# Graph network over a 4096-node adjacency: another order of work in the head, and the first block's x in two transfers

### What does this kernel compute?

```python
def _L0_gnn_ref(x, adj, W1, W2):
    def _gc_layer(x, adj, W):
        support = adj @ x
        return jnp.concatenate([x, support], axis=1) @ W
    h = jax.nn.relu(_gc_layer(x, adj, W1))
    return jax.nn.relu(_gc_layer(h, adj, W2))

def _L1_gnn_ref(cur, incidence_m):
    head = (incidence_m > 0).astype(incidence_m.dtype)
    head = head / jnp.maximum(jnp.sqrt(jnp.sum(head * head, axis=-1, keepdims=True)), 1e-12)
    inc = incidence_m + head
    return (inc @ cur) / jnp.sum(inc, axis=-1, keepdims=True)

h = jnp.maximum(_layernorm(x, axis=-1), 0.0)      # eps 1e-5
x = x + _L0_gnn_ref(h, adj, W1, W2)
h = jnp.maximum(_layernorm(x, axis=-1), 0.0)
x = x + _L1_gnn_ref(h, adj)
```

### What was edited?

Block 0's x comes in two transfers of 64 partitions each, one issued by SyncE and one by ScalarE, in pieces of 4 KB, where there were four of one row tile each, in pieces of 1 KB; the sums of block 0 begin when both halves are there. The norm statistics go block by block for blocks 0 to 3 and in pairs after that. Tile 2 of block 0 is scaled by ScalarE and not by VectorE. The low part of the first weight is made by VectorE and not by GpSimd. In the VectorE program the counts of chunks come later, and in the ScalarE and VectorE programs the splits of chunks 0 to 3 stand at other places.

```diff
--- before.py
+++ after.py
@@ -46,7 +46,7 @@
 LAST_TURN, LAST_SUM, LAST_SQUARE, LAST_NORM = 1, 4, 5, 6
 FINISH = 4
 X_LOADS = NB // 2
-LN_HEAD = 1 + X_LOADS
+LN_HEAD = 2 + X_LOADS
 HEAD_RING = 4
 HEAD_CHUNKS = NC // NB
 
@@ -56,7 +56,7 @@
 
 BY_TILE = 2
 
-SCALED = {0: (1, 2, 3), 1: (1, 3), 2: (1, 3)}
+SCALED = {0: (1, 3), 1: (1, 3), 2: (1, 3)}
 SCALED_ALL = sum(len(tiles) for tiles in SCALED.values())
 
 
@@ -212,7 +212,7 @@
         g_hi_ready = sem("g_hi_ready")
         g_lo_ready = sem("g_lo_ready")
         x_loaded = [sem(f"x_loaded{i}") for i in range(X_LOADS)]
-        x_first = [sem(f"x_first{t}") for t in range(IT)]
+        x_first = [sem(f"x_first{half}") for half in range(2)]
         normed = sem("normed")
         scaled = sem("scaled")
         xblk_loaded = sem("xblk_loaded")
@@ -290,6 +290,10 @@
             bank = (turned[:, 0, :], turned[:, 1, :], main[:, 1, 0, :], main[:, 1, 1, :])[t]
             return bank[:, 0:K * P].rearrange("p (k n) -> p k n", k=K)
 
+        def ln_of(b):
+
+            return b + 1 if b < 4 else b // 2 + 3
+
         def scaled_before(b):
 
             return sum(len(tiles) for a, tiles in SCALED.items() if a < b)
@@ -382,8 +386,7 @@
 
         @block.sync
         def _(sp):
-            for t in range(0, IT, 2):
-                sp.dma_start(x_all[:, 0, t, :], x_rows[0, :, t, :]).then_inc(x_first[t], 16)
+            sp.dma_start(x_all[0:P // 2, 0, :, :], x_rows[0, 0:P // 2, :, :]).then_inc(x_first[0], 16)
             sp.dma_start(w_raw[0], w[W_ORDER[0][0], :, :, :]).then_inc(w_loaded[0], 16)
             sp.dma_start(x_all[:, 1, :, :], x_rows[1, :, :, :]).then_inc(x_loaded[0], 16)
             sp.dma_start(w_raw[1], w[W_ORDER[1][0], :, :, :]).then_inc(w_loaded[1], 16)
@@ -509,11 +512,11 @@
             def split_w(n):
 
                 place = W_ORDER[n][1]
+                pool.wait_ge(w_lo_ready, n)
                 pool.wait_ge(w_hi_ready, n + 1)
                 nc.gpsimd.tensor_tensor(w_of[place][LO], w_raw[n], w_of[place][HI].bitcast(f32), ALU.subtract
                                         ).then_inc(w_lo_ready, 1)
 
-            split_w(0)
             pool.wait_ge(x_loaded[0], 16)
             for n in range(2, 4):
                 pool.dma_start(w_raw[n], w[W_ORDER[n][0], :, :, :]).then_inc(w_loaded[n], 16)
@@ -648,7 +651,7 @@
                 nc.scalar.activation(dest[:, tiles(b), :], source, ACT.Copy).then_inc(g_hi_ready, 1)
 
             def head_norm(b):
-                act.wait_ge(rstd_ready, b // 2 + 2 if b else 1)
+                act.wait_ge(rstd_ready, ln_of(b))
                 for t in range(IT):
                     if t in SCALED.get(b, ()):
                         continue
@@ -786,8 +789,7 @@
                     return
                 nc.scalar.activation(hi_pair(i), pair_at(i), ACT.Copy).then_inc(hi_ready, 2)
 
-            for t in range(1, IT, 2):
-                act.dma_start(x_all[:, 0, t, :], x_rows[0, :, t, :]).then_inc(x_first[t], 16)
+            act.dma_start(x_all[P // 2:P, 0, :, :], x_rows[0, P // 2:P, :, :]).then_inc(x_first[1], 16)
             act.wait_ge(const_step, 2)
             nc.scalar.activation(col_b[:, 0:2], ones[:, :], ACT.Sqrt)
             nc.scalar.activation(ones_r[:, :], ones[:, :], ACT.Copy).then_inc(ones_ready, 1)
@@ -800,22 +802,30 @@
             ln_root(2, OTHER)
             head_g(0)
             head_norm(1)
-            split_chunk(0)
             for t in range(IT):
                 tile_h(1, t)
+            split_chunk(0)
             split_chunk(1)
-            ln_root(3, TWO)
+            ln_root(3, ONE)
             head_g(1)
             head_norm(2)
             split_w(2)
-            for b in range(2, NB):
+            head_h(2)
+            split_chunk(2)
+            ln_root(4, OTHER)
+            split_chunk(3)
+            head_norm(3)
+            head_g(2)
+            for b in range(3, NB):
                 head_h(b)
-                if b + 1 < NB:
+                if 4 <= b < NB - 1:
                     head_norm(b + 1)
                 for c in head_chunks(b - 1):
                     split_chunk(c)
-                if b % 2 == 0 and b + 2 < NB:
-                    ln_root(b // 2 + 3, TWO)
+                if b in (3, 4):
+                    ln_root(b + 2, TWO)
+                if b == 3:
+                    head_norm(4)
                 head_g(b)
             split_w(3)
             for c in head_chunks(NB - 1):
@@ -908,7 +918,7 @@
 
             def scale_x(b):
 
-                dve.wait_ge(rstd_ready, b // 2 + 2 if b else 1)
+                dve.wait_ge(rstd_ready, ln_of(b))
                 for t in SCALED[b]:
                     n = b % 2 * IT + t
                     nc.vector.tensor_scalar(x_all[:, b, t, :], x_all[:, b, t, :], rstd[:, n:n + 1], shift[:, n:n + 1],
@@ -1145,59 +1155,82 @@
                 dve.wait_ge(cols_step, at + 3)
                 nc.vector.reciprocal(rdeg[:, group], col_a[:, group]).then_inc(cols_step, 1)
 
-            def head_chunk(c):
-                count_chunk(c)
-                split_chunk(c)
+            def split_w_first():
+                dve.wait_ge(w_hi_ready, 1)
+                place = w_of[W_ORDER[0][1]]
+                lo_of(place[LO], w_raw[0], place[HI]).then_inc(w_lo_ready, 1)
 
             nc.vector.memset(lo[:, 0, 0:BW].bitcast(f32), 0.0).then_inc(nothing_ready, 1)
+            for half in range(2):
+                dve.wait_ge(x_first[half], 16)
             for t in range(IT):
-                dve.wait_ge(x_first[t], 16)
                 last = ln_sums([x_all[:, 0, t, :]], t)
             ln_stats(last, 1, ONE)
             ln_rstd(1, ONE)
             scale_x(0)
-            dve.wait_ge(x_loaded[0], 16)
-            ln_sums([x_all[:, 1, 0, :]], IT)
+            split_w_first()
             for t in range(IT):
                 tile_h(0, t)
-            ln_stats(ln_sums([x_all[:, 1, t, :] for t in range(1, IT)], IT + 1), 2, OTHER)
+            dve.wait_ge(x_loaded[0], 16)
+            ln_stats(head_sums(1), 2, OTHER)
+            dve.wait_ge(x_loaded[1], 16)
+            ln_sums([x_all[:, 2, 0, :]])
             ln_rstd(2, OTHER)
             scale_x(1)
             head_g(0)
-            dve.wait_ge(x_loaded[1], 16)
-            ln_sums([x_all[:, 2, 0, :]])
             for t in range(IT):
                 tile_h(1, t)
-            ln_sums([x_all[:, 2, t, :] for t in range(1, IT)], 1)
-            ln_stats(head_sums(3), 3, TWO)
+            ln_stats(ln_sums([x_all[:, 2, t, :] for t in range(1, IT)], 1), 3, ONE)
             split_chunk(0)
-            dve.wait_ge(normed, normed_before(2))
-            ln_rstd(3, TWO)
+            dve.wait_ge(normed, normed_before(1))
+            ln_rstd(3, ONE)
             scale_x(2)
             split_chunk(1)
-            count_chunk(0)
+            ln_stats(head_sums(3), 4, OTHER)
             head_g(1)
             head_h(2)
-            count_chunk(1)
-            for b in range(2, NB):
-                chunks = head_chunks(b - 1)
-                stats_now = b % 2 == 0 and b + 2 < NB
-                if b > 2:
-                    head_h(b)
-                for c in chunks[:1]:
-                    head_chunk(c)
-                if stats_now:
-                    dve.wait_ge(x_loaded[b // 2 + 1], 16)
-                    head_sums(b + 2)
-                    ln_stats(head_sums(b + 3), b // 2 + 3, TWO)
-                for c in chunks[1:]:
-                    head_chunk(c)
-                if stats_now:
-                    dve.wait_ge(normed, normed_before(b + 2))
-                    ln_rstd(b // 2 + 3, TWO)
+            dve.wait_ge(normed, normed_before(2))
+            ln_rstd(4, OTHER)
+            split_chunk(2)
+            split_chunk(3)
+            count_chunk(0)
+            head_g(2)
+
+
+            counted = 1
+            for b in range(3, NB):
+                head_h(b)
+                first_chunk, second_chunk = head_chunks(b - 1)
+                if b == 3:
+                    dve.wait_ge(x_loaded[2], 16)
+                    head_sums(4)
+                    ln_stats(head_sums(5), 5, TWO)
+                    count_chunk(1)
+                    dve.wait_ge(normed, normed_before(4))
+                    ln_rstd(5, TWO)
+                split_chunk(first_chunk)
+                count_chunk(counted + (b == 3))
+                if b == 4:
+                    dve.wait_ge(x_loaded[3], 16)
+                    head_sums(6)
+                    ln_stats(head_sums(7), 6, TWO)
+                split_chunk(second_chunk)
+                count_chunk(counted + 1 + (b == 3))
+                if b == 4:
+                    dve.wait_ge(normed, normed_before(6))
+                    ln_rstd(6, TWO)
+                counted += 2 + (b == 3)
+                if b >= NB - 2:
+                    count_chunk(counted)
+                    counted += 1
                 head_g(b)
             for c in head_chunks(NB - 1):
-                head_chunk(c)
+                split_chunk(c)
```

(5 more changed lines are left out.)

### What does the profiler show before the change?

One profiled execution on the slowest core, in us unless ns is written; L12 is line 12 of the kernel. 1 busy time (PEld: TensorE's weight loads), 2 busy tenths in 40 slices (PEclk: granted clock), 3 DMA queues, 4 the chain that ended last, 5 costly groups with the idle time before them and its releaser, 6 DMA issues.

```text
span 1167.4 us, 14968 instructions
## 1 busy us (share of the span) xinstructions
PE 1159.2 (99%) x5375; PEld 964.6 (83%) x5375; DVE 995.2 (85%) x935; ACT 627.2 (54%) x844; POOL 61.7 (5%) x109
## 2 busy tenths in 40 slices
PE   8999999999999999999999999999999999999998
PEld 7888888888888888888888888888888888888887
DVE  8988978878887788888989889887999989989987
ACT  5556656556565643354445544545676666566331
POOL 2000000000000000000000000000000000000000
PEclk9999999999999999999999999999999999999999
DMA  7679989888898869898999998989999999998550
GB/s 288 221 254 323 312 317 331 298 319 292 323 324 312 313 214 311 313 318 318 304 337 301 325 317 314 336 297 358 395 371 373 368 375 357 357 388 313 213 185 36
DMA packets 101160, 359.63 MB, mean 308 GB/s; under 512 B 11168, under 2 KB 12000, under 8 KB 101088
## 3 DMA queue, kind: packets, MB, share of 16 engines
q1 hardware_dynamic: 88032, 312.78, 74.9%
q0 software_dynamic: 12768, 45.65, 10.8%
q10 hardware_dynamic: 288, 0.26, 0.1%
HBM read 303.04 MB, written 55.61 MB: 307 GB/s over the span
## 4 chain that ended last, share of the span: by engine, by line
PE 96%; DVE 2%; issue 0%; ACT 0%; DMA 0%; SPq 0%; DVEq 0%
PE main L1298 31%; PE main L1300 31%; PE main L1299 31%; PE made L1298 1%; PE made L1300 1%; PE made L1299 1%; PE made L1387 1%; DVE stats L878 1%; DVE lo L874 0%; PE turned L1325 0%; DMA x_all<-x_rows 0%; DVE h_head L872 0%; DVE x_all L914 0%; DVE mv L886 0%; DVE g_lo L874 0%
## 5 line engine op out<-in xcount | busy, mean ns | idle before, releaser
L1300 PE MATMUL main<-lo,g_hi 128*128 128x512 f32 x1280 | 498.3, 389 | 0.0
L1298 PE MATMUL main<-hi,g_hi 128*128 128x512 f32 x1196 | 468.1, 391 | 0.5 <-DVE lo L874 0.5
L1299 PE MATMUL main<-hi,g_lo 128*128 128x512 f32 x1196 | 465.5, 389 | 0.0
L767 ACT ACTIVATE hi<-raw 128x1024 fp32r<-128x1024 f32 x256 | 270.4, 1059 | 275.1 <-PE main L1300 221.3
L874 DVE TENSOR_TENSOR lo<-raw,hi 128x1024 fp32r<-128x1024 f32 x256 | 313.0, 1223 | 119.7 <-PE main L1300 117.0
L1300 PEld LDWEIGHTS main<-lo,g_hi 128*128 128x128 f32 x1280 | 240.2, 188 | 50.1
L1298 PEld LDWEIGHTS main<-hi,g_hi 128*128 128x128 f32 x1196 | 224.5, 188 | 48.2 <-issue 1.5
L1299 PEld LDWEIGHTS main<-hi,g_lo 128*128 128x128 f32 x1196 | 224.6, 188 | 45.2
L950 DVE SCALAR_TENSOR_TENSOR acc<-raw,acc 128x1024 f32<-128x1024 f32 x120 | 146.7, 1223 | 0.8
L1298 PE MATMUL main<-hi_last,g_hi 128*128 128x512 f32 x336 | 130.9, 390 | 0.0
L1299 PE MATMUL main<-hi_last,g_lo 128*128 128x512 f32 x336 | 130.7, 389 | 0.0
(11 more groups left out here) (169 smaller groups left out, 1128.3 us busy)
## 6 DMA issues: line engine op xcount, KB each, us to landing
raw<-adj_t SPq DMA_DIRECT2D x280, 512.0 KB, 5.9
rows_late<-adj_rows SPq DMA_DIRECT2D x64, 512.0 KB, 8.6
inc_mem<-made SPq DMA_DIRECT2D x46, 512.0 KB, 6.6
nat<-adj_rows SPq DMA_DIRECT2D x32, 512.0 KB, 5.9
xblk<-adj_rows SPq DMA_DIRECT2D x32, 512.0 KB, 6.1
h_old<-h_mem POOLq DMA_DIRECT2D x28, 512.0 KB, 7.2
raw_first<-inc_mem SPq DMA_DIRECT2D x22, 512.0 KB, 6.4
raw_first<-adj_t SPq DMA_DIRECT2D x22, 512.0 KB, 6.3
```

The costliest lines, as they stand in the source:

```text
L767: nc.scalar.activation(hi_at(n), raw_at(n), ACT.Copy).then_inc(hi_ready, 1)
L1298: nc.tensor.matmul(dest, stationary[HI], moving[HI], start=start, stop=False)
L1299: nc.tensor.matmul(dest, stationary[LO], moving[HI], start=False, stop=False)
L1300: return nc.tensor.matmul(dest, stationary[HI], moving[LO], start=False, stop=stop)
```

### What were the times without the change?

| what | value |
|---|---|
| time, median of 3 runs | 1169.19 us (1169.1 to 1170.7) |
| time of the profiled execution | 1169.21 us |
| its span in the profile | 1167.4 us |
| TensorE matmul busy | 1159.2 us, 99% of the span |
| VectorE busy | 995.2 us, 85% |
| ScalarE busy | 627.2 us, 54% |
| GpSimd busy | 61.7 us, 5% |
| granted TensorE clock | 1.00 of full speed |

### What was expected?

The prediction took TensorE to bound the kernel: a lead of 1.7 to 2 us, part given back through VectorE, leaving 0.9 us net, 1169.2 - 0.9 = 1168.3 us, range 1166.9 to 1169.8.

### What happened to the run time?

The edit hardly moved the run time (+0.26%).

The changed kernel takes 1172.38 us (median, 1170.66 to 1173.09) against 1169.2 us of the kernel before: a ratio of 1.0026 with a 95% interval of 1.0018 to 1.0034. It is slower by about 3 us, where 0.9 us less was forecast. The profiled execution took 1173.03 us with a span of 1171.1 us, 3.7 us more than before.

What follows compares the result with a forecast made beforehand.

Steps and rivals of the forecast that it cites:

- when x lands: Start of block 0: larger pieces, one issue per queue land x about 0.5 us sooner; rstd same time or 0.3 us later.
- The worst case: Start and blocks 4, 5: x no earlier, ring places freed late, costing TensorE over 1.5 us more than gained; 1170.7 us.
- counted as a shift: TensorE's windows full after about 45 us: the change only shifts the later stream by what the head gains or loses.
- the lead in the middle: TensorE up to block 2's turn: an earlier first product and block 2's earlier norm make 1.7 to 2 us.
- the 1.18 us wait at block 2's turn: Block 2's norm no longer waits for block 3's sums and aggregates (about 1.7 us), so this TensorE wait should go.
- the shorter scaling: VectorE, block 0: two undisturbed scalings about 0.8 us, three took 2.01; helps `made` start 0.5 to 0.7 us earlier.
- what is given back: VectorE up to block 5: added work and waits; block 4's norm just in time (0.7 us), block 5's low part holds TensorE.
- the forecast net: Whole kernel: the lead less the part given back, 0.9 us faster than 1169.2 us.

### Why was the prediction wrong?

**The main cause.** The two transfers of 64 partitions are what made the kernel slower; the new order of work is not. With the order alone, and block 0's x in its four row-tile transfers, the kernel took 1168.94 us (ratio 0.9997, 0.9988 to 1.0007); with the two transfers alone it took 1172.67 us, about as much as with the whole change (1172.38 us). The transfers act in three steps, 3.4 us in all over the order alone:

- *x lands later*: in the changed kernel the sums wait for it until 5.53 us, and with the same joint wait behind four row-tile transfers until 4.86 us. By medians, the two-transfer kernel that keeps its clock takes 1171.28 us and the four-transfer kernel with the joint wait 1169.83 us: 1.4 us, or 1.0 us by the estimate in the third step.
- *no sum runs before all of x is there*: with four row tiles, waiting for all of them before the first sum instead of summing each as it lands cost 0.9 us (1169.83 against 1168.94 us).
- *TensorE's clock falls*: its fourteen idle-filling products end at 6.70 us, block 0's turn comes at 9.66, and in the 2.96 us between TensorE does nothing. The granted clock of the stretch from 9 to 15 us is 0.50, that is 1.2 instead of 2.4 GHz; block 0 takes 9.21 us from its turn to the next, and 7.13 us with 26 idle-filling products instead of 14, where the clock stays at 1.00. That kernel took 1171.28 us: 1.1 us of the median at least. Its 26 products end at 10.02 us and let no turn start sooner; an estimate from the start of the first turn (1.92 us behind that of the order alone, so 1168.94 + 1.92 = 1170.86 us with the clock kept) gives the clock 1.5 us. The Trainium skill, in "TensorE: Matmul & The Clock Gate" (Part 1: The HAM clock gate), names these two levels and puts an idle TensorE on the lower one; the trace agrees: its clock falls between 8 and 9 us, with TensorE idle, and stays at 0.50 until behind 15 us.

**The step that failed: when x lands.** The prediction let larger pieces and one issue per queue bring x about 0.5 us sooner, and had rstd at the same time or 0.3 us later. Nothing in the profile of before measured such a transfer. x came 1.1 us later (5.53 against 4.45 us), and the norm's last step (shift) at 8.72 instead of 6.99 us. The worst case as the prediction put it, at 1170.7 us, had x land no earlier and counts free the ring late, so that blocks 4 and 5 cost more. Its first half came true and more; the ring was loaded late too (2 GB/s between 27 and 36 us, where it was 260), but TensorE never waited for a raw chunk: its waits at blocks 4 and 5 were for the norm and for VectorE's low part. The clock was not in that case at all.

**The step that was left out: the clock.** The kernel before had only 0.67 us between its last idle-filling product and the first turn. A later norm was counted as a shift, not as idle time in which the clock can fall; it was worth 1.1 to 1.5 us of the median and 2.1 us in the profiled execution (9.21 against 7.12 us for block 0).

**What was right: the lead in the middle.** That block 2's norm would no longer wait for block 3's sums, so that the 1.18 us wait at block 2's turn goes, held. So did the shorter scaling, two tiles in 0.73 us instead of three in 2.01; with the order alone the first product of `made` started 0.84 us earlier than before (9.17 against 10.01), where 0.5 to 0.7 was forecast. A lead of 1.7 to 2 us was forecast for the new order; with the order alone block 2's turn came 2.2 us earlier than before (21.97 against 24.13) and block 4's 2.6 us (41.30 against 43.89).

**Right in kind, too small in size: what is given back.** A wait of 0.7 us at block 4's turn and one for block 5's low part were forecast. Measured were 0.75 and 1.20 us, and block 4's turn took 1.82 instead of 1.03 us, which the forecast did not have. With the order alone the lead so fell from 2.6 us at block 4 to 1.8 at block 5 and 0.5 at block 6. Block 7's turn was 0.45 us earlier than before (71.20 against 71.65) and the medians differ by 0.27 us, which the interval of the ratio (0.9988 to 1.0007) doesn't tell from nothing; the forecast net was 0.9 us. These waits are the same in the changed kernel, but they did not absorb the late start: every turn from block 1 to block 7 was 4.0 us later than with the order alone. VectorE's chain starts from the same x and takes up TensorE's turns and products in turn; its low part for block 5, behind which TensorE waits, released TensorE at 63.02 us against 59.02, 4.0 us later as well, so it had no slack to give.

**Why the two transfers are slow.** What the runs show: it is not the traffic behind them, for with nothing else in flight the sums still started at 5.53 us; the number of transfers is at most a part, for two of 128 partitions with 2 KB pieces and the same bytes let the sums start at 4.62 us in their profiled execution, and took 1170.93 us, 1.1 us over four row tiles with the same joint wait and 1.45 us under the changed kernel.

The traces also show where the time goes. The two halves are moved one behind the other, with both queues busy only between 3 and 3.5 us: with nothing else in flight ScalarE's half landed 3.7 us after its issue and SyncE's 4.8 us, and SyncE's queue moved nothing before 3 us. In the changed kernel it was 3.8 and 4.8 us, and with 26 idle-filling products SyncE's half came first (3.9 us) and ScalarE's last (5.0). The two transfers of 128 partitions moved together and landed after 3.6 and 3.8 us. Whether the half of the partitions or the 4 KB piece does this stays open: they came together in every such run here.

The Trainium skill, in "SBUF — State Buffer" (Door 1: The DMA port swizzle), says that a transfer's bandwidth depends on how many of the 16 ports its partitions reach, and that partitions 0 to 63 share eight of them, 64 to 127 the other eight. By that rule each of the two transfers alone has half the ports. The trace agrees as far as it goes: one behind the other they moved 0.52 MB in 2.25 us, which is 230 GB/s and not the 400 GB/s of later stretches. No run here shows one half alone.

### What carries over to other kernels?

Where the first stage hangs on one small load, let the work begin on its first part, and don't trade that for fewer or larger pieces without a trace of such a load: here the trade cost about 2 us by itself (1.9 us at the first turn, 2.3 us by medians with the clock kept). Any delay of the first real TensorE work must be counted with the clock it may lose, and the idle-filling products sized to reach that work; when a start is moved, move their number too. A wait further on, behind a busy engine, absorbs a late start only if that engine isn't late by the same cause.

### What did the runs show of the hardware?

- A load of 512 KB with nothing else in flight was complete for its waiter 4.8 us after its issue: 1.5 us until the first bytes, 2.25 us of traffic, and 1.0 us from the last bytes to the waiting instruction's start. The Trainium skill, in "DMA: Bandwidth & Descriptors" (Anatomy of one DMA), puts about 2 us of fixed cost on a DMA issued by GpSimd, most of it behind the last byte; here, on SyncE's and ScalarE's queues, 1.0 us of the 2.5 us without traffic lay there, so the larger part came before it.
- Two transfers of 64 partitions each (0 to 63 and 64 to 127, 256 KB, 4 KB pieces), issued at the same time by SyncE and ScalarE, were moved one behind the other but for about half a microsecond: in each of the four traces one landed 3.7 to 3.9 us after its issue and the other 4.8 to 5.0. Two of 128 partitions and 256 KB landed after 3.6 and 3.8 us.
- In one profiled execution (four row tiles with the joint wait) TensorE had idled 1.49 us before block 0's turn and the clock fell, though only behind the turns (1.00 up to 10 us, 0.70 from 10 to 11); in another (two transfers of 128 partitions) it had idled 2.32 us and the clock stayed. Each idled another 0.37 us behind the turns. The length of the gap alone didn't tell which would happen.
- A VectorE instruction of 128x4 elements took 1.04 us instead of 0.17 with the weight's split on GpSimd, and a scaling of 128x256 took 1.36 instead of 0.41 us beside that split in the kernel before. With the split on VectorE the longest of these took 0.25 and 0.41 us.
